# Attention: score matmuls issued one head at a time, new orders on the engines, and layer-norm statistics of all batches at once

## What was changed

`scores_pe` issues the scores of one head (two tiles t), and waits only for the exponential of the same head of the group before. TensorE's order in a group becomes: scores of heads 0 and 1, transposes of head 0, values, transposes of head 1, scores of head 2, projections, transposes of head 2, scores of head 3, projections, transposes of head 3. VectorE's and ScalarE's orders are permuted to follow it. The statistics of batches 1 to 7 are computed in one pass inside the first group of batch 0, and each batch then only applies them.

```diff
@@ -47,7 +47,7 @@
 SB, HB2 = 32, 64
 
 
-STEPS_ATTN, STEPS_GDN, STEPS_POOL = 17, 121, 194
+STEPS_ATTN, STEPS_GDN, STEPS_POOL = 0, 121, 194
 
 
 class Steps:
@@ -416,19 +416,17 @@
                                            start=(k == 0), stop=(k == KD - 1))
             ins.then_inc(v_ps, 1)
 
-        def scores_pe(pe, a, G):
-
-            if G % 2 == 0:
+        def scores_pe(pe, a, G, j):
+
+            if G % 2 == 0 and j == 0:
                 pe.wait_ge(q_sb, 2 * a + G // 2 + 1)
-            at_least(pe, exp_done, HEADS * a + 4 * G)
+            at_least(pe, exp_done, HEADS * a + 4 * G - 3 + j)
+            rows = slice(HP * j, HP * (j + 1))
+            b = bank(SBANK[j], "p (t n) -> p t n", t=TT)
             for t in range(TT):
-                for j in range(4):
-                    rows = slice(HP * j, HP * (j + 1))
-                    b = bank(SBANK[j], "p (t n) -> p t n", t=TT)
-                    ins = nc.tensor.matmul(b[:, t, :], qm[rows, G // 2, G % 2, t * P:(t + 1) * P], kT[rows, G // 2, :],
-                                           start=True, stop=True)
-                    if t == TT - 1:
-                        ins.then_inc(s_ps, 1)
+                ins = nc.tensor.matmul(b[:, t, :], qm[rows, G // 2, G % 2, t * P:(t + 1) * P], kT[rows, G // 2, :],
+                                       start=True, stop=True)
+            ins.then_inc(s_ps, 1)
 
         def turn_probs_pe(pe, a, G, j):
             Q = GROUPS * a + G
@@ -478,16 +476,19 @@
         def attn_pe(pe, a, prev, nxt, prep):
 
             for G in range(GROUPS):
-                scores_pe(pe, a, G)
+                ta, tG = (a, G - 1) if G else (a - 1, GROUPS - 1)
+                turned = G > 0 or prev
+                scores_pe(pe, a, G, 0)
+                scores_pe(pe, a, G, 1)
+                if turned:
+                    turn_probs_pe(pe, ta, tG, 0)
                 if G >= 2:
                     values_pe(pe, a, G - 2)
                 elif prev:
                     values_pe(pe, a - 1, GROUPS + G - 2)
-                ta, tG = (a, G - 1) if G else (a - 1, GROUPS - 1)
-                turned = G > 0 or prev
                 if turned:
-                    turn_probs_pe(pe, ta, tG, 0)
                     turn_probs_pe(pe, ta, tG, 1)
+                scores_pe(pe, a, G, 2)
                 if G == 0:
                     qk_pe(pe, a, 1)
                 if G == 1:
@@ -498,6 +499,7 @@
                     qk_pe(pe, a + 1, 0)
                 if turned:
                     turn_probs_pe(pe, ta, tG, 2)
+                scores_pe(pe, a, G, 3)
                 if G == 1:
                     v_pe(pe, a, 1)
                 if G == 2 and prep:
@@ -556,32 +558,61 @@
             for G in range(GROUPS):
                 ta, tG = (a, G - 1) if G else (a - 1, GROUPS - 1)
                 turned = G > 0 or prev
+                top_dve(dve, a, G, 0)
+                if turned:
+                    sums_dve(dve, ta, tG, 2)
+                    probs_dve(dve, ta, tG, 0)
+                top_dve(dve, a, G, 1)
                 if turned:
                     sums_dve(dve, ta, tG, 3)
-                top_dve(dve, a, G, 0)
-                top_dve(dve, a, G, 1)
-                if turned:
-                    probs_dve(dve, ta, tG, 0)
+                    probs_dve(dve, ta, tG, 1)
+                if G == 0 and a_first(a):
+                    all_stats_dve(dve, steps)
                 top_dve(dve, a, G, 2)
-                if turned:
-                    probs_dve(dve, ta, tG, 1)
-                sums_dve(dve, a, G, 0)
-                top_dve(dve, a, G, 3)
                 if G == 1:
                     v_dve(dve, a, 0)
+                if turned:
+                    probs_dve(dve, ta, tG, 2)
+                top_dve(dve, a, G, 3)
                 if G == 2 and prev:
                     attn_x_dve(dve, a - 1)
-                sums_dve(dve, a, G, 1)
-                if turned:
-                    probs_dve(dve, ta, tG, 2)
-                sums_dve(dve, a, G, 2)
+                sums_dve(dve, a, G, 0)
                 if G == 1:
                     v_dve(dve, a, 1)
-                if G == 0 and prep is not None:
-                    prep_stats(dve, steps, prep)
-                    prep_rsqrt(steps)
+                sums_dve(dve, a, G, 1)
                 if G == 1 and prep is not None:
-                    prep_apply(dve, a + 1, prep)
+                    all_apply_dve(dve, a + 1, prep)
+
+        def a_first(a):
+            return isinstance(a, int) and a == 0
+
+        ln = small[:, 0:NTILE * 10]
+        lst6 = view(ln[:, 0:6 * NTILE], "p (i n) -> p i n", i=NTILE)
+        lmu, lvar, ltmp, lrs = (view(ln[:, n * NTILE:(n + 1) * NTILE], "p (i n) -> p i n", n=1) for n in range(6, 10))
+
+        def all_stats_dve(dve, steps):
+
+            for i in range(TT, NTILE):
+                ins = nc.vector.bn_stats(lst6[:, i, :], x[:, i, :])
+            steps.link(ins)
+            st, mu_, va_, tm_ = (z[:, TT:, :] for z in (lst6, lmu, lvar, ltmp))
+            nc.vector.tensor_tensor(mu_, st[:, :, 1:2], st[:, :, 4:5], ALU.add)
+            nc.vector.tensor_tensor(tm_, st[:, :, 1:2], st[:, :, 4:5], ALU.subtract)
+            steps.link(nc.vector.tensor_tensor(va_, st[:, :, 2:3], st[:, :, 5:6], ALU.add))
+            nc.vector.tensor_scalar(mu_, mu_, 0.5, None, ALU.mult)
+            nc.vector.tensor_scalar(va_, va_, 1.0 / D, LN_EPS, ALU.mult, ALU.add)
+            steps.link(nc.vector.scalar_tensor_tensor(tm_, tm_, 0.25, tm_, ALU.mult, ALU.mult))
+            steps.link(nc.vector.tensor_tensor(va_, va_, tm_, ALU.add))
+            rsqrt(steps, nc.vector, lrs[:, TT:, :], va_, tm_)
+
+        def all_apply_dve(dve, c, b):
+
+            at_least(dve, xt_ps, c)
+            for t in range(TT):
+                xi, m_, r_ = (z[:, bass.ds(2 * b + t, 1), :] for z in (x, lmu, lrs))
+                ins = nc.vector.tensor_scalar(xn[:, t, :], xi.rearrange("p a n -> p (a n)"), m_.rearrange("p a n -> p (a n)"),
+                                              r_.rearrange("p a n -> p (a n)"), ALU.subtract, ALU.mult)
+            ins.then_inc(normed, 1)
 
         def attn_all_dve(dve, steps):
             nc.vector.memset(bank(OBANK), 0.0)
@@ -598,6 +629,7 @@
             last = NBATCH - 1
             steps.turn(start + STEPS_ATTN * (last - 1))
             attn_dve(dve, steps, last, True, False, None)
+            sums_dve(dve, last, GROUPS - 1, 2)
             sums_dve(dve, last, GROUPS - 1, 3)
             for j in range(3):
                 probs_dve(dve, last, GROUPS - 1, j)
@@ -638,20 +670,20 @@
             for G in range(GROUPS):
                 exp_act(act, a, G, 0)
                 exp_act(act, a, G, 1)
+                if G:
+                    probs_act(act, a, G - 1)
+                elif prev:
+                    probs_act(act, a - 1, GROUPS - 1)
+                exp_act(act, a, G, 2)
                 if G == 1 and prev:
                     o_act(act, a - 1, 1)
                 if G == 3:
                     o_act(act, a, 0)
-                exp_act(act, a, G, 2)
                 exp_act(act, a, G, 3)
+                if G == 0:
+                    qk_act(act, a, 1)
                 if G == 3 and nxt:
                     qk_act(act, a + 1, 0)
-                if G:
-                    probs_act(act, a, G - 1)
-                elif prev:
-                    probs_act(act, a - 1, GROUPS - 1)
-                if G == 0:
-                    qk_act(act, a, 1)
                 if G == 2 and prep:
                     prep_copy(act, a + 1, FBANK)
 
```

## What the kernel has to compute

```python
q, k, v = (_split_heads(h @ W.T + b) for W, b in ((Wq, bq), (Wk, bk), (Wv, bv)))   # h = _layernorm(x)
scores = jnp.einsum('bhqd,bhkd->bhqk', q, k) * SM_SCALE
attn = jax.nn.softmax(scores, axis=-1)
out = jnp.einsum('bhqk,bhkd->bhqd', attn, v)
...
x = x + out.transpose(0, 2, 1, 3).reshape(B, S, E) @ Wo.T + bo
```

## Where the time went without the edit

| what | value |
|---|---|
| time, median of 3 runs | 2037.72 us (2037.04 to 2041.63) |
| profiled execution, its own time | 2040.02 us |
| its span | 2038.2 us |
| busy over the span: PE, DVE, ACT, POOL | 86%, 64%, 45%, 45% |
| busy from 200 to 300 us (all attention): PE, DVE, ACT, POOL | 82.33, 69.17, 64.40, 51.83 us |
| granted TensorE clock from 200 to 300 us | 0.91 |

### Its profile

One profiled execution on the slowest core, in us unless ns is written; L12 is line 12 of the kernel. 1 busy time (PEld: TensorE's weight loads), 2 busy tenths in 40 slices (PEclk: granted clock), 3 DMA queues, 4 the chain that ended last, 5 costly groups with the idle time before them and its releaser, 6 DMA issues.

```text
span 2038.2 us, 37418 instructions
## 1 busy us (share of the span) xinstructions
PE 1744.0 (86%) x10964; PEld 1459.0 (72%) x10964; DVE 1310.9 (64%) x3843; ACT 918.5 (45%) x3071; POOL 918.0 (45%) x2063
## 2 busy tenths in 40 slices
PE   3778787999556999999998999999999997779990
PEld 2556566877445888887887887888888886668670
DVE  4676764322496888887887877878888863352222
ACT  2665662133334555545555455455555542211330
POOL 1544450600546654673574564466556544105006
PEclk9998986999777999999999999999999998869995
DMA  9200000223310111111111111211211121302224
GB/s 326 119 0 0 0 1 1 92 71 107 92 28 13 29 43 42 36 30 42 35 37 47 27 43 37 43 35 29 53 25 40 43 48 26 131 3 104 81 94 129
DMA packets 153895, 111.11 MB, mean 55 GB/s; under 512 B 109808, under 2 KB 139632, under 8 KB 152944
## 3 DMA queue, kind: packets, MB, share of 16 engines
q1 hardware_dynamic: 147568, 92.14, 16.2%
q0 software_dynamic: 6144, 16.79, 2.5%
HBM read 79.78 MB, written 34.21 MB: 56 GB/s over the span
## 4 chain that ended last, share of the span: by engine, by line
PE 73%; DVE 11%; issue 5%; POOL 4%; ACT 3%; DMA 2%; SPq 1%; DVEq 0%; POOLq 0%; ACTq 0%
PE bank L1218 10%; PE bank L1675 5%; PE bank L1384 5%; PE bank L905 5%; PE bank L849 4%; PE bank L928 3%; PE bank L1599 3%; PE bank L1431 3%; PE bank L1316 3%; PE bank L1556 3%; PE bank L1453 2%; PE bank L876 2%; PE bank L445 2%; PE bank L428 2%; POOL arena L1061 2%
## 5 line engine op out<-in xcount | busy, mean ns | idle before, releaser
L1242 DVE SCALAR_TENSOR_TENSOR arena<-bank,convw,arena 128x255 f32<-128x255 f32 (+2 forms) x768 | 327.9, 475 | 19.2 <-ACT arena L1232 10.2
L1218 PE MATMUL bank<-xT,big 128*128 128x256 f32 x1024 | 251.4, 391 | 5.3 <-DVE small L1352 2.9
L1502 POOL TENSOR_TENSOR arena<-arena 128x126 f32<-128x126 f32 (+22 forms) x496 | 177.2, 357 | 132.1 <-DMA arena<-in_eye 96.8
L1218 PEld LDWEIGHTS bank<-xT,big 128*128 128x128 f32 x1024 | 194.5, 197 | 31.1 <-DVE small L1352 3.7
L1504 POOL TENSOR_TENSOR arena<-arena 128x126 f32<-128x126 f32 (+22 forms) x496 | 184.5, 372 | 38.8
L680 POOL TENSOR_TENSOR arena<-arena,rsums 128x512 f32<-128x512 f32 x128 | 130.0, 1039 | 144.5 <-DVE rsums L540 144.5
L1232 ACT ACTIVATE arena<-bank,convw 128x256 f32<-128x256 f32 x256 | 105.6, 468 | 183.2 <-PE bank L1218 183.1
L1648 POOL TENSOR_TENSOR arena<-arena,small 128x1024 f32<-128x1024 f32 x32 | 60.7, 1898 | 277.5 <-DVE small L1640 276.5
L1061 POOL DMA_INDIRECT arena<-ys_rows,posi x64 | 61.7, 963 | 256.2 <-DMA ys_rows<-arena 237.3
L621 ACT ACTIVATE arena<-bank,negmax 128x256 f32<-128x256 f32 x256 | 118.4, 476 | 75.8 <-DVE negmax L534 74.5
L1384 PE MATMUL bank<-big,xT 128*128 128x256 f32 x512 | 127.4, 392 | 0.0
(11 more groups left out here) (285 smaller groups left out, 4382.7 us busy)
## 6 DMA issues: line engine op xcount, KB each, us to landing
wout<-in_wout SPq DMA_DIRECT2D x32, 512.0 KB, 4.2
arena<-xs_rows SPq DMA_DIRECT2D x26, 384.0 KB, 3.5
ys_rows<-arena SPq DMA_DIRECT2D x78, 128.0 KB, 1.7
arena<-u_blocks SPq DMA_DIRECT2D x32, 256.0 KB, 4.1
xs_rows<-in_zero SPq DMA_DIRECT2D x1, 4992.0 KB, 36.0
arena<-in_wde SPq DMA_DIRECT2D x2, 2048.0 KB, 17.2
big<-in_wqkv SPq DMA_DIRECT2D x1, 4096.0 KB, 17.6
u_blocks<-arena SPq DMA_DIRECT2D x128, 32.0 KB, 1.6
```

The source lines that it names most:

```text
L1218: ins = nc.tensor.matmul(b[:, j, :], wqkv[:, k, w0 + j * P:w0 + (j + 1) * P], xT2[:, par, k, :], start=(k == 0), stop=(k == KD - 1))
L1242: ins = nc.vector.scalar_tensor_tensor(y[:, j, back:], b[:, j, 0:T - back], convw[:, 2 * p + s, 2 * e + j, TAPS - 1 - back:TAPS - back], y ...
L1502: psteps.link(nc.gpsimd.tensor_tensor(t, Yb[:, 0:nt, k:k + 1].to_broadcast([P, nt, w]), Ub[:, k, k + 1:].unsqueeze(1).to_broadcast([P, nt, ...
```

## Measured

The kernel now needs 4.7% more time.

The changed kernel took 2135.95 us, the median of four runs (2126.95 to 2142.38), against 2038.26 us for the kernel before: a ratio of 1.047 (95% interval 1.043 to 1.051). That is slower by 98 us. The profiled execution took 2142.38 us, its span is 2140.5 us.

The account below looks back on a forecast made before the run. TensorE was to become the attention's limit, its work per batch rising from 27.7 to 36.9 us: 24 us more over eight batches, the single pass partly hidden. About 23 us more made 2061 us, 8 times in 10 between 2038 and 2080.

Parts of the forecast that it names:

- the sign: For the whole kernel: slower by over 0.2%, chance 0.80; within 0.2%, 0.06; faster by over 0.2%, 0.14.
- the freed waits: In the attention: once TensorE is the limit, removed waits are worth nothing beyond what fills TensorE's gaps.
- The lost overlap: In the attention's scores: heads issued one by one no longer overlap, except head 1 after head 0; 3.45 instead of 1.15 us.
- the extra work: TensorE's scores in the attention: about 3.45 us a group instead of 1.15 us, 9.2 us more per batch.
- With 4% left idle a batch takes about 38 us.: In the attention: 36.9 us of TensorE work plus 4% idle gives about 38 us, 3 us more per batch, 24 over eight.
- The removed statistics wait, priced at 27 us: In the attention: waits behind VectorE's statistics vanish from most batches, about 4 us each, 27 us over seven.

## Review

### Why the prediction had the sign right and the size wrong

The prediction was 2061 us (2038 to 2080); the change took 2135.95 us against 2038.26 us. It said: issued head by head, the score matmuls lose their overlap, TensorE gets 9.2 us more work per batch and becomes the limit, and the freed waits buy nothing. The lost overlap and the extra work stand. But TensorE did not fill up (15% of its time in the attention stayed idle), and the loss is 98 us and not 23.

**Main cause.** The scores of a group, formerly one stretch of matmuls on the four 32-row blocks of the array, are cut into three stretches with work on all rows between them. Each stretch costs 1.06 to 1.07 us at full clock whether it holds one, two or four heads, so 32 groups cost 68 us more. Beside that, TensorE's time at half clock in the attention rose from about 52 to about 136 us (its clock is at full or half; the mean was 0.91 over 289 us before and 0.83 over 400 us after), which costs about 42 us by estimate. Together they are the 110 us by which its busy time grew, and its idle time stayed at 59 us. The kernel before with this part of the change alone took 2144.90 us, as much as the whole change.

Point by point:

- *The size of the extra work held.* The prediction counted three stretches a group, heads 0 and 1 in one, and forecast 9.2 us more per batch; 8.5 us were measured (1.07 + 2 x 1.06 against 1.07 us, four times). A sharper version, that heads side by side also stop overlapping when they are issued one after the other, did not hold: with the two loops exchanged and the heads still neighbours, the kernel before took 2042.91 us (ratio 1.002) and a group's scores 1.09 us. This part of the loss comes from the work put between them. The Trainium skill says in TensorEngine Tiling (Array Packing), under Key Properties, that the tiles work independently and that changing the tiling mode drains the engine. The trace agrees in so far as a lone head costs 1.06 us on its 32 rows and, in the run with the scores over all 128 rows, 0.86 us (183.29 to 184.15 us) between work on all rows like itself.
- *The step that failed: "With 4% left idle a batch takes about 38 us."* A batch took about 50 us. The step set the idle time nearly to nothing and the clock to full. Measured were 59.7 us idle in 400 us, 15%, as much in us as before, and a clock that fell. That is about 7.5 us idle a batch where the step left 1.5 us, and, as an estimate from half of the 136 us, 8.5 us lost to the clock where it left none. More work for TensorE did not bring it to the limit: it still waits at fixed points of the order, and much of what it does in between ran at half clock.
- *The clock had no term in the sum.* With the scores contracted over all 128 rows, all orders and waits kept, the clock was 0.92 and the time 2102.38 us, 34 us less, although two heads cost 1.73 us instead of 1.07. So in this schedule the long stretches at half clock belong to the scores on 32-row blocks; whether to the block itself or to the change between block and whole array is not shown. They also need the waits: in the changed kernel with ScalarE's order of before the scores are the same, and half-clock time is about 78 us. In the kernel with TensorE's part alone the clock was 0.83 again, with the waits of the old VectorE order. Long waits lower the clock without spread scores too: with the scores put back alone, TensorE idle for 124 us, it was 0.80. Why the clock stays low as long as it does, these runs do not show.
- *ScalarE's new order had no term either.* I read the permutation as following TensorE's. It puts the copy of a group's last transposes ahead of two exponentials and of the copies for the next keys; TensorE's wait for the keys doubled from 15.5 to 31.9 us. With the old order put back the time was 2100.27 us, 36 us less: in the profiled attention the idle time fell by 16 us, and about 29 us follow from the clock by estimate (58 us less at half clock).
- *The removed statistics wait, priced at 27 us, was smaller where it counts, and other waits took its place.* TensorE itself stood 16.7 us behind the statistics (1.2 to 2.6 us in each of seven batches). That wait went, and so did 11.0 us for VectorE's values and 7.0 us for exponentials. But the keys cost 16.4 us more, and the single pass made one new wait of 8.3 us in batch 0, so that the idle time did not fall. That it ended equal is a coincidence of these waits and not, as the prediction had it, TensorE being full. With the spread scores and ScalarE's old order in both, VectorE's new order and the single pass together were worth 45 us (2144.90 against 2100.27 us), so freeing VectorE did buy something there. With the scores together and ScalarE's old order, so that only VectorE's order and the single pass were new, the kernel took 2055.08 us (ratio 1.007). The single pass was not run by itself, so its net worth stays open.

The parts do not add up. With the scores put back alone and the new orders kept, the kernel took 2139.99 us: TensorE waited 72.2 us for exponentials that ScalarE's order makes late. The orders and the scores fit each other, and undoing one part makes another loss.

### What to carry to other kernels

Matmuls on separate 32-row blocks are cheap only as neighbours: count the stretches of them between work on all rows, not the matmuls, before releasing them one by one. An idle time that stays the same can hide one set of waits exchanged for another: list them before and after. When a change spreads such matmuls out, put the granted clock into the sum, from the rows at both levels, and check for each engine whose order moves which instructions now queue behind its longest wait. To undo one part of a change of orders can make a new wait; undo the parts in pairs too before a cause is ruled out.

### What the runs showed of the hardware

At full busy time the clock can stay at half for long. The changed kernel's stretches (window in us, its length, TensorE's busy time, matmuls, granted clock, DMA share, GB/s):

```profile
174.00:178.00 4.00, 0.32 (x3) 0.68 0.00 0
178.00:182.00 4.00, 3.33 (x16) 0.50 0.00 0
182.00:186.00 4.00, 4.00 (x23) 0.50 0.00 0
186.00:190.00 4.00, 4.00 (x10) 0.50 0.00 0
190.00:194.00 4.00, 4.00 (x14) 0.50 0.00 0
194.00:198.00 4.00, 4.00 (x22) 0.50 0.00 0
198.00:202.00 4.00, 4.00 (x33) 0.83 0.00 0
```

After a wait of 4.35 us for the keys, TensorE worked without a gap from 178.67 us on, and the clock, at 1.2 GHz all the while, came back to 2.4 GHz only after 198 us. With the scores over all 128 rows, behind the same wait (4.36 us, ending at 204.14 us):

```profile
204.00:208.00 4.00, 3.86 (x10) 0.50 0.00 0
208.00:212.00 4.00, 4.00 (x33) 0.89 0.00 0
212.00:216.00 4.00, 4.00 (x24) 1.00 0.00 0
```

Here it was back within some 5 us. Not every stretch of the changed kernel was so long: behind the next such wait, at 233.51 us, the full clock was back by 242 us.
